# A graph network on one core: GpSimd waits once for two chunks of gathers in the attention stage

### What is the reference?

```python
def _L2_gnn_ref(feat, W_src, b_src, W_dst, b_dst, W_v, b_v, src, dst):
    ...
    a = f_src[src] + f_dst[dst]
    e = jnp.where(a >= 0, a, NEG_SLOPE * a)
    sa = _edge_softmax(e, dst, n)
    m = f_v[src] * sa
    rst = jax.ops.segment_sum(m, dst, num_segments=n)
    return rst.reshape(n, HEADS * OUT_FEATS)
```

### Which lines change?

Ahead of an even chunk GpSimd waits for the semaphore values that used to be awaited ahead of the odd chunk after it; ahead of an odd chunk it waits for nothing.

```diff
                 pool.wait_ge(gstaged, 1)
                 for c in range(NC):
                     h = c % R
-                    if c >= R:
-                        pool.wait_ge(ga, c - R + 1)
-                        pool.wait_ge(gv, c - R + 1)
+                    if c >= R and c % 2 == 0:
+                        pool.wait_ge(ga, c - R + 2)
+                        pool.wait_ge(gv, c - R + 2)
                     for k in range(CT):
                         t = c * CT + k
                         rows_of(G[:, h, k, :], tab_sv, src_n[:, t:t + 1], ggath[h])
```

### What did one profiled run look like?

The page is one execution under the profiler, slowest core; times in us unless marked ns, Lnnn a source line. Parts: engine busy times, 40 slices in busy tenths (PEclk is TensorE's granted clock), DMA queues, the critical chain, the costliest instruction groups (busy, mean ns, idle before and its releaser), DMA issues.

```text
span 2830.4 us, 37099 instructions
## 1 busy us (share of the span) xinstructions
PE 2060.1 (73%) x11354; PEld 1272.9 (45%) x11508; DVE 1717.3 (61%) x2705; ACT 1013.9 (36%) x1883; POOL 1626.7 (57%) x1664
## 2 busy tenths in 40 slices
PE   2775103664506436899899699999999999998798
PEld 1222101222203315455445466666666666666454
DVE  6998602231203213544343399999999999999633
ACT  0000001321202110122101277777777777777500
POOL 1777777777777772120001477777777777777100
PEclk7655555776757657899999799999999999999799
DMA  9998997995528457333687499999999999999253
GB/s 385 375 366 312 368 360 253 398 358 189 198 70 299 128 189 209 120 111 128 213 268 240 140 292 315 308 316 305 311 309 307 310 309 311 310 308 296 73 174 120
DMA packets 511173, 732.57 MB, mean 259 GB/s; under 512 B 70775, under 2 KB 366642, under 8 KB 511077
## 3 DMA queue, kind: packets, MB, share of 16 engines
q1 hardware_dynamic: 439512, 617.11, 64.7%
q0 software_dynamic: 65680, 109.05, 13.1%
q10 hardware_dynamic: 5884, 5.21, 0.6%
HBM read 402.27 MB, written 328.90 MB: 258 GB/s over the span
## 4 chain that ended last, share of the span: by engine, by line
POOL 33%; PE 30%; issue 15%; DMA 13%; DVE 7%; ACT 2%; SPq 0%; POOLq 0%; another core or an unknown queue 0%; DVEq 0%; ACTq 0%
POOL adj_d L637 23%; POOL G L627 10%; DMA G<-tab_sv,src_e 8%; PE PS L1002 6%; PE PS L1011 5%; PE PS L715 3%; PE PS L1032 2%; PE PS L855 2%; PE PS L1057 2%; PE PS L1027 2%; DMA adj_d<-D,place 2%; PE PS L1026 1%; DVE V L1768 1%; DMA G<-adj_d 1%; DVE V L1767 1%
## 5 line engine op out<-in xcount | busy, mean ns | idle before, releaser
L637 POOL DMA_INDIRECT adj_d<-D,place x782 | 785.9, 1005 | 293.6 <-issue 233.9
L627 POOL DMA_INDIRECT G<-tab_sv,src_e x784 | 757.3, 966 | 239.4 <-issue 220.0
L1026 PE MATMUL PS<-ident,G 128*128 128x128 f32 x784 | 219.1, 279 | 88.8 <-DMA G<-tab_sv,src_e 84.4
L1027 PE MATMUL PS<-VT 128*128 128x128 f32 x1568 | 274.8, 277 | 0.0
L2103 DVE TENSOR_TENSOR_SCAN RB<-mring,RB,PS 128x512 f32<-128x512 bf16 x196 | 249.5, 1273 | 16.5 <-PE PS L1032 12.4
L2083 DVE TENSOR_TENSOR_SCAN HTx<-PS,HTx,D 128x512 f32<-128x512 f32 x196 | 250.2, 1277 | 0.0
L2088 DVE TENSOR_TENSOR_SCAN ST<-PS,ST,M 128x512 f32<-128x512 f32 x196 | 250.1, 1276 | 0.0
L1027 PEld LDWEIGHTS PS<-VT 128*128 128x128 f32 x1568 | 243.4, 196 | 0.0
L876 PE MATMUL PS<-OSF,AH 128*128 128x512 bf16 (+2 forms) x226 | 74.2, 418 | 215.4 <-DVE OSF L2049 213.3
L1469 ACT ACTIVATE X<-G 128x512 f32<-128x512 f32 (+1 forms) x151 | 99.0, 665 | 354.6 <-DMA G<-adj_d 354.6
L678 POOL DMA_INDIRECT run_d<-AH,head_i x25 | 24.0, 959 | 345.1 <-ACT AH L1574 339.6
(11 more groups left out here) (423 smaller groups left out, 4232.5 us busy)
## 6 DMA issues: line engine op xcount, KB each, us to landing
frac_d<-OSF SPq DMA_DIRECT2D x196, 512.0 KB
adj_d<-RB SPq DMA_DIRECT2D x7, 12800.0 KB, 75.0
G<-adj_d SPq DMA_DIRECT2D x161, 512.0 KB, 6.3
run_d<-RB SPq DMA_DIRECT2D x4, 12992.0 KB
VT<-run_d SPq DMA_DIRECT2D x196, 256.0 KB
wts_d<-X SPq DMA_DIRECT2D x149, 256.0 KB, 6.6
mring<-cut_d SPq DMA_DIRECT2D x196, 128.0 KB
HTx<-seg_d SPq DMA_DIRECT2D x196, 128.0 KB
```

The lines of the kernel that those rows point to most:

```text
L627: pool.indirect_dma_start(dest, None, table, bass.IndirectOffsetOnAxis(ap=idx, axis=0)).then_inc(done, 16)
L637: pool.indirect_dma_start(adj_d, bass.IndirectOffsetOnAxis(ap=place[:, 2 * w + k:2 * w + k + 1], axis=0), pay[:, w, k, :], None).then_inc( ...
L1026: nc.tensor.matmul(o, G[:, h, k, 0:F], ident[:, :], is_transpose=True, start=k == 0, stop=False, skip_group_check=True)
L1027: last = nc.tensor.matmul(o, GZ[:, h, k, :], HM[:, q, k * P:(k + 1) * P], start=False, stop=False, skip_group_check=True)
```

### How long did it take before?

| | |
|---|---|
| time, median of 3 runs | 2829.63 us (2829.09 to 2829.95) |
| the profiled execution | 2832.13 us, span 2830.4 us |
| POOL busy | 1626.7 us, 57% |
| PE busy | 2060.1 us, 73% |
| DVE busy | 1717.3 us, 61% |
| ACT busy | 1013.9 us, 36% |
| from 2100 to 2300 us, of 200 us | PE 183.27, DVE 191.81, POOL 152.19, ACT 148.96, granted clock 1.00, DMA share 1.00, 309 GB/s |

### Did it help?

Change in run time: +0.62%.

| | before | after |
|---|---|---|
| median of 8 runs | 2830.85 us (2826.95 to 2833.24) | 2848.82 us (2843.52 to 2852.05) |
| ratio, 95% interval | | 1.0062 [1.0051, 1.0073] |
| profiled execution | 2832.13 us, span 2830.4 us | 2849.08 us, span 2847.3 us |

The change makes the kernel 0.62% slower: 17.5 us by this ratio, 18.0 us between the medians. The whole interval lies above 1, and the time lies above the range that I gave.

The account below looks back on a forecast made before the run. The prediction took GpSimd's gathers to set attention's pace: 2829.6 us, less 0 for fewer waits, plus 2.7 for the stage's start, plus about 1.5 for short stops, gives 2834 us, range 2828 to 2846.

Parts of the forecast that it names:

- likeliest case: Whole kernel: time within 0.2% of before, chance 0.57; faster by over 0.2% had 0.05, slower by over 0.2% had 0.38.
- the pacemaker of attention: Attention: GpSimd's 784 gathers at 1.27 us each, idle time included, make 997 us of the stage's roughly 1003 us.
- Taking waits away: Ahead of attention's chunks: the two waits show no cost of their own, so halving their number removes almost nothing, 0 us.
- the slack in the middle of the stage: Middle of attention, chunks 120 and 124 read: transposes end before the even chunk's gathers start, so slack is small but positive.
- a forecast of 2.7: Start of attention, chunk 12: GpSimd stands still about 2.7 us for chunk 9's transposes, and that time is not given back.
- a forecast of 1.5: Rest of attention: a few short stops where the slack of 0.3 us runs out, about 1.5 us in all.
- The opposite case: Attention: late gathers stop each of 98 pairs 0.2 us, about 20 us, giving 2850 us; slower by over 0.2%: chance 0.38.

### Why was the prediction wrong?

The prediction was 2834 us, 3 to 5 us over before, in a range of 2828 to 2846 us, with no measurable change as the likeliest case. The kernel took 2848.82 us, 0.62% more.

**What held.** The prediction took GpSimd as the pacemaker of attention, and the traces agree: a gather takes 0.95 us as a rule (0.966 in the mean), the next starts 0.30 us later, no idle stretch was longer in the kernel before, and attention grew by what GpSimd stopped. Taking waits away was to bring nothing. The runs show no gain from it: with the earlier demand and half of the waits the ratio was 1.0062 [1.0051, 1.0073], with the same demand and all of them 1.0066 [1.0042, 1.0090]. The missing wait ahead of odd chunks does no harm either: with the earlier demand put off to the third gather of each pair (an even chunk and the odd one after it), the ratio was 1.0004 [0.9992, 1.0015]. And the change's real content is the earlier demand, one chunk's completion sooner ahead of every even chunk.

**The main cause.** That earlier demand stops GpSimd. With it alone and every wait of before kept, the kernel took 2845.8 us, ratio 1.0066 [1.0042, 1.0090]: the whole loss. In the changed kernel GpSimd stops 37 times for 25.2 us (30 times ahead of a pair's first gather, 15.1 us, and 7 times ahead of its second, 10.1 us), the idle time before its gathers goes from 239.4 to 264.3 us, and attention, from its first gather to its last, from 1002.8 to 1026.3 us. The rest of the launch varies by several microseconds from one execution to the next, so the timed loss, 17.5 us, is the better figure for the whole.

**The step that failed first: the slack was compared with zero.** The prediction said that the slack in the middle of the stage, 0.3 to 1 us between the end of the value transposes and the chunk's first gather, was small but positive, and put 1.5 us for the places where it runs out. It had read two chunks; over the 86 even chunks from 24 on the slack is 0.97 us in the mean and runs from -0.33 to 1.85. The trace after shows that GpSimd needs 0.75 us from that end to its next gather: value transposes of chunk 53 end at 1889.31 us, chunk 56 starts at 1890.06 us, and nearly every stop ends at the same distance. In the kernel before, 22 of those 86 chunks have less than 0.75 us, and what they lack adds up to 6.6 us; only two have less than zero, by 0.4 us together. The stops ahead of first gathers came to 15.1 us where 4.2 were forecast: 4.6 us at chunk 12 for a forecast of 2.7, and 10.5 us at all others for a forecast of 1.5. With all pairs early but seven, and no late second gather, the stops ahead of first gathers came to 13.2 us and the ratio was 1.0036 [1.0022, 1.0051]. The Trainium skill's page Perfetto Trace Analysis, section "Summary: the profiler window per engine type", says that propagation of a semaphore lies outside the windows that the profile reports, and that TensorE's end is an estimate. The trace agrees in that the 0.75 us belongs to no row of either engine; how it divides into propagation, an error of the modelled end and GpSimd's own restart, no run here shows.

**The step that was missing: work hidden between two gathers.** The prediction had no term for this. At every 104th gather something in GpSimd's stream keeps the second gather of a pair until 3.74 us after the end of the awaited transposes (4.04 us in 3 of the 28 cases, seven in each of four kernels with the early demand there), where 0.75 + 1.25 = 2.00 us would be the normal rhythm. Before, the wait ahead of it had been met about one chunk, 5 us, sooner, so it never showed. The early demand uncovered it seven times, 10.1 us in all. With the early demand at just those seven waits of 192 the kernel was at a ratio of 1.0029 [1.0020, 1.0039]. What it is stays open. It goes by the number of gathers: 104 apart both with nine and with ten instructions to the pair, that is with one wait instruction or two beside the eight gathers (the change took 96 of the program's 37099 instructions away, one for each odd chunk from 5 on). That it is the start of a new block of GpSimd's instructions doesn't fit this: the packets of the instruction queue came about 102 gathers apart before the change and 114 apart after it.

**The opposite case** that the prediction named, pairs that stop for 0.2 us each because gathers land late, giving 2850 us, was close to what came in its total: 25.2 us over 96 pairs is 0.26 us. That is in good part luck, as 10.1 of the 25.2 us are the late second gathers, which it did not know of. For the stops ahead of first gathers it had half of the reason: from a chunk's last gather to TensorE's first transpose it takes 5.5 to 7.7 us before the change, 6.5 us in the mean (chunks 24 on), and this spread fits the pattern that only some chunks stop. What it lacked is the 0.75 us, which leaves about 0.2 us of the mean slack of 0.97 us to take up the spread.

### What carries over to other kernels?

When two waits are merged into one, write down which completion the new wait asks for and when, and hold the slack against the time that the handoff itself takes, not against zero; the trace of a kernel in which the engine does stop gives that time, as that of the changed kernel did here. If the engine that waits is the pacemaker, give it the later of the two demands as late as the buffers allow: asking for it before the third gather of the pair instead of the first, 2.5 us later, took the loss away (1.0004 against 1.0062). A wait met long ago showed no cost here: the gather behind it came after the same 0.30 us as any other, so there was little to win by removing it.

### What did the runs show of the hardware that I had not expected?

- The handoff from TensorE's modelled end to GpSimd's next gather is very regular: 0.75 us, within 0.01 us, at nearly every stop of the changed kernel and of the two with every wait kept and the demand early at even or at all chunks, and 1.04 to 1.44 us at a few.
- Every 104 gathers GpSimd's stream holds up to 1.75 us of hidden time. It shows only if the wait just ahead of it is met late; in all four kernels that had the early demand there it came at the same gathers, 121, 225, 329, 433, 537, 641 and 745, counted from 0.
- The profile's name for what ended an idle stretch is of no use for GpSimd here: 55 gathers of the kernel before are put down to TensorE with an idle time of 0.3 us, the same as all others, and the 4.9 us stop after the change is put down to "issue".
